# A decoder layer on one core: the third stage sums and transposes its weighted values in PSUM by identity matmuls

### What does this kernel compute?

```python
def _mha(x, Wqkv, bqkv, Wo, bo):
    S, B, _ = x.shape            # S = 4 here, B = 512
    hd = D // H
    qkv = x @ Wqkv.T + bqkv
    q, k, v = jnp.split(qkv, 3, axis=-1)
    to_heads = lambda t: t.reshape(S, B, H, hd).transpose(1, 2, 0, 3)
    q, k, v = (to_heads(q), to_heads(k), to_heads(v))
    scores = jnp.einsum('bhqd,bhkd->bhqk', q, k) * (1.0 / np.sqrt(hd))
    att = jax.nn.softmax(scores, axis=-1)
    o = jnp.einsum('bhqk,bhkd->bhqd', att, v)
    o = o.transpose(2, 0, 1, 3).reshape(S, B, D)
    return o @ Wo.T + bo
...
y = _layer_norm(x + _mha(x, Wqkv, bqkv, Wo, bo), g1, be1)
z = _layer_norm(y + _moe(y, Wg, W1, b1, W2, b2), g2, be2)
```

### What was edited?

The two additions over the four weighted values are removed. Each of the four weighings now signals by itself and writes to a buffer of its own, `weighed`, instead of `prod`. TensorE takes each 128x128 block of weighted values as the stationary operand of a matmul against the identity, and accumulates the four values of a query in PSUM, which leaves their sum transposed: 32 matmuls a round where there were 8 transposes. Both column halves of a query are done before the next query. VectorE's scores no longer wait for the last addition, its weighing waits until the blocks of the round before have been read.

```diff
--- before.py
+++ after.py
@@ -182,7 +182,7 @@
         sc = sb("sc", [P, TPB, B, B, HC], ctx=ctx_c)
         scm = sb("scm", [P, TPB, B, HC], ctx=ctx_c)
         scs = sb("scs", [P, TPB, B, HC], ctx=ctx_c)
-        o_c = sb("o_c", [P, 2, B, D], ctx=ctx_c)
+        weighed = sb("weighed", [P, B, B, D], ctx=ctx_c)
         oT_c = sb("oT_c", [P, KT, S], ctx=ctx_c)
         yT_c = sb("yT_c", [P, KT, S], ctx=ctx_c)
         lg = sb("lg", [P, NT, E], ctx=ctx_c)
@@ -277,7 +277,7 @@
         c_qkv_ps, c_qkv = sem("c_qkv_ps"), sem("c_qkv")
         c_prod, c_sc, c_max, c_exp_in, c_exp = sem("c_prod"), sem("c_sc"), sem("c_max"), sem("c_exp_in"), sem("c_exp")
         c_sum, c_inv, c_att = sem("c_sum"), sem("c_inv"), sem("c_att")
-        c_av, c_half, c_o = sem("c_av"), sem("c_half"), sem("c_o")
+        c_av = sem("c_av")
         c_otr, c_oT, c_proj, c_sumr, c_cen, c_y = sem("c_otr"), sem("c_oT"), sem("c_proj"), sem("c_sumr"), sem("c_cen"), sem("c_y")
         c_ytr, c_yT, c_lg, c_lg_out, c_arg = sem("c_ytr"), sem("c_yT"), sem("c_lg"), sem("c_lg_out"), sem("c_arg")
 
@@ -1059,8 +1059,6 @@
 
                 def scores_c(p):
                     v.wait_ge(c_qkv, 6 * p + B)
-                    if p > 0:
-                        v.wait_ge(c_o, p)
                     for s in range(B):
                         last = v.tensor_tensor(prod[:, s, :, :], qkv[:, p, :, D:2 * D],
                                                qkv[:, p, s, 0:D].unsqueeze(1).broadcast_to([P, B, D]), ALU.mult)
@@ -1089,17 +1087,13 @@
                 def weigh_all(p):
                     v.wait_ge(c_qkv, 6 * p + 6)
                     v.wait_ge(c_att, p + 1)
+                    if p > 0:
+                        v.wait_ge(c_otr, KT * p)
                     for s in range(B):
-                        last = v.tensor_tensor(prod[:, s, :, :].rearrange("p k (h d) -> p k h d", h=HC),
-                                               qkv[:, p, :, 2 * D:3 * D].rearrange("p k (h d) -> p k h d", h=HC),
-                                               sc[:, p, s, :, :].unsqueeze(3).broadcast_to([P, B, HC, DC]), ALU.mult)
-                    last.then_inc(c_av, 1)
-                    v.wait_ge(c_av, p + 1)
-                    v.tensor_tensor(prod[:, :, 0:2, :], prod[:, :, 0:2, :], prod[:, :, 2:4, :], ALU.add).then_inc(c_half, 1)
-                    if p >= 2:
-                        v.wait_ge(c_otr, KT * (p - 1))
-                    v.wait_ge(c_half, p + 1)
-                    v.tensor_tensor(o_c[:, p % 2, :, :], prod[:, :, 0, :], prod[:, :, 1, :], ALU.add).then_inc(c_o, 1)
+                        v.tensor_tensor(weighed[:, s, :, :].rearrange("p k (h d) -> p k h d", h=HC),
+                                        qkv[:, p, :, 2 * D:3 * D].rearrange("p k (h d) -> p k h d", h=HC),
+                                        sc[:, p, s, :, :].unsqueeze(3).broadcast_to([P, B, HC, DC]), ALU.mult)\
+                            .then_inc(c_av, 1)
 
                 def out_c(p):
 
@@ -1524,15 +1518,18 @@
                             last.then_inc(c_qkv_ps, 1)
 
                 def project_o(p):
-                    pe.wait_ge(c_o, p + 1)
                     if p == 0:
                         pe.wait_ge(c_uT, 3 * KT)
                     else:
                         pe.wait_ge(c_lg_out, p)
-                    for k in range(KT):
-                        for t in range(B):
-                            last = pe.transpose(ps[:, 6 + k, t * P:(t + 1) * P], o_c[:, p % 2, t, k * P:(k + 1) * P], ident[:, :])
-                        last.then_inc(c_otr, 1)
+                    for t in range(B):
+                        pe.wait_ge(c_av, p * B + t + 1)
+                        for c in range(KT):
+                            for k in range(B):
+                                last = pe.matmul(ps[:, 6 + c, t * P:(t + 1) * P], weighed[:, t, k, c * P:(c + 1) * P],
+                                                 ident[:, :], start=k == 0, stop=k == B - 1)
+                            if t == B - 1:
+                                last.then_inc(c_otr, 1)
                     pe.wait_ge(c_oT, p * KT + KT)
                     for t in range(B):
                         for k in range(KT):
```

### What did one profiled run look like?

The page is one execution under the profiler, slowest core; times in us unless marked ns, Lnnn a source line. Parts: engine busy times, 40 slices in busy tenths (PEclk is TensorE's granted clock), DMA queues, the critical chain, the costliest instruction groups (busy, mean ns, idle before and its releaser), DMA issues.

```text
span 2612.3 us, 34910 instructions
## 1 busy us (share of the span) xinstructions
PE 2139.7 (82%) x11246; PEld 1415.1 (54%) x11246; DVE 1480.6 (57%) x2174; ACT 1278.3 (49%) x2324; POOL 696.0 (27%) x747
## 2 busy tenths in 40 slices
PE   3438777738999999999999999999999997747881
PEld 2226565625565565565565565565565564537881
DVE  3876777744664664664664664664664666920015
ACT  1226666625565565565565565565565562202220
POOL 1233434332232232232232232232232231022223
PEclk8668999968999999999999999999999998858995
DMA  1000000010110110110110110100110101017882
GB/s 54 0 0 0 0 0 0 0 55 25 43 35 26 44 34 26 43 36 26 46 32 26 46 32 26 46 33 26 46 32 26 49 6 54 1 43 272 289 286 87
DMA packets 75273, 127.38 MB, mean 49 GB/s; under 512 B 7664, under 2 KB 59504, under 8 KB 69360
## 3 DMA queue, kind: packets, MB, share of 16 engines
q1 hardware_dynamic: 67088, 71.52, 8.8%
q0 software_dynamic: 8160, 55.54, 6.0%
HBM read 116.82 MB, written 10.22 MB: 49 GB/s over the span
## 4 chain that ended last, share of the span: by engine, by line
PE 52%; DVE 20%; issue 12%; ACT 9%; DMA 3%; POOL 2%; SPq 1%; DVEq 1%; POOLq 0%; ACTq 0%
PE ps L1420 13%; PE ps L1393 11%; PE ps L1368 9%; PE ps L1471 5%; ACT prob_a L636 3%; PE ps L1615 3%; ACT q_dup L706 3%; DVE q_dup L984 3%; DMA ys<-sorted_y 2%; DVE k_st L994 2%; DVE nmax L961 2%; PE ps L1480 2%; DVE nmax_a L902 2%; PE ps L1331 2%; PE ps L1312 2%
## 5 line engine op out<-in xcount | busy, mean ns | idle before, releaser
L513 POOL TENSOR_SCALAR prob<-prob,rinv 128x1536 f32<-128x1536 f32 x256 | 396.2, 1548 | 1169.7 <-DVE rinv L966 1169.7
L1393 PE MATMUL ps<-k_st,q_dup 128*128 128x512 f32 x1536 | 464.9, 421 | 63.5 <-DVE k_st L994 51.6
L687 ACT ACTIVATE prob<-ps,nmax 128x1536 f32<-128x1536 f32 x256 | 394.8, 1542 | 204.8 <-DVE nmax L961 204.8
L961 DVE TENSOR_REDUCE nmax<-ps 128x1 f32<-128x1536 f32 x256 | 447.9, 1750 | 74.3 <-PE ps L1393 58.2
L1420 PEld LDWEIGHTS ps<-ident,prob 128*128 128x128 f32 x3072 | 361.8, 141 | 188.7 <-issue 100.5
L1420 PE MATMUL ps<-ident,prob 128*128 128x128 f32 x3072 | 445.1, 277 | 10.4 <-ACT probT L698 8.3
L698 ACT ACTIVATE probT<-ps 128x512 f32<-128x512 f32 x512 | 288.5, 595 | 316.3 <-PE ps L1420 316.2
L1471 PE MATMUL ps<-probT,v_b 128*64 128x512 f32 x1536 | 343.9, 597 | 0.0
L976 DVE COPY probT<-ps 128x512 f32<-128x512 f32 x256 | 177.0, 691 | 279.8 <-PE ps L1420 279.8
L1393 PEld LDWEIGHTS ps<-k_st,q_dup 128*128 128x128 f32 x1536 | 260.8, 190 | 137.3 <-DVE k_st L994 69.1
L984 DVE SCALAR_TENSOR_TENSOR q_dup<-ps,q_dup 64x512 fp32r<-64x512 f32 x128 | 88.1, 688 | 246.1 <-ACT q_dup L706 243.1
(11 more groups left out here) (205 smaller groups left out, 2805.1 us busy)
## 6 DMA issues: line engine op xcount, KB each, us to landing
memT<-in_ctxT SPq DMA_DIRECT2D x32, 1024.0 KB, 5.8
wq_s<-in_b_wq SPq DMA_DIRECT2D x32, 128.0 KB, 2.2
wk_s<-in_b_wk SPq DMA_DIRECT2D x32, 128.0 KB, 2.3
wm_s<-in_b_wm SPq DMA_DIRECT2D x32, 128.0 KB, 2.5
wv_s<-in_b_wv SPq DMA_DIRECT2D x32, 128.0 KB, 5.7
wo_s<-in_b_wo SPq DMA_DIRECT2D x32, 128.0 KB, 2.1
sorted_y<-zeros SPq DMA_DIRECT2D x1, 2944.0 KB, 11.0
ys<-sorted_y SPq DMA_DIRECT2D x23, 128.0 KB, 3.2
```

The lines of the kernel that those rows point to most:

```text
L513: g.tensor_scalar(prob[:, u % NPROB, :], prob[:, u % NPROB, :], rinv[:, u:u + 1], 1.0, ALU.mult, ALU.mult)\
L687: a.activation(prob[:, u % NPROB, :], ps[:, 3 * (u % 2):3 * (u % 2) + 3, :], ACT.Exp, bias=nmax[:, u:u + 1], accum_out=rsum[:, u:u + 1]).t ...
L961: v.tensor_reduce(nmax[:, u:u + 1], ps[:, 3 * (u % 2):3 * (u % 2) + 3, :] .rearrange("p a n -> p (a n)"), AX, ALU.max, negate=True).then_i ...
L1393: last = pe.matmul(ps[:, 3 * (u % 2) + c, :], q_dup[:, h, part, qt * P:(qt + 1) * P], k_st2[:, h, c * 512:(c + 1) * 512], start=part == 0, ...
```

### How long did it take before?

| what | value |
|---|---|
| time, median of 3 runs (lowest, highest) | 2617.55 us (2609.8, 2618.82) |
| the profiled execution's own time, and its span | 2614.14 us, 2612.3 us |
| busy over the span: PE, DVE, ACT, POOL | 82%, 57%, 49%, 27% |
| mean granted TensorE clock | 0.929 of full speed |
| third stage, from its first VectorE work to the last step of the router's choice | 2176.2 to 2316.9 us of the span |

### Faster or slower?

Run time went up by 0.79%.

The changed kernel takes 2634.39 us (median of 4 runs, 2631.52 to 2635.98), the kernel before 2613.68 us (median of 4, 2607.26 to 2618.82). The ratio is 1.0079, with a 95% interval of 1.0051 to 1.0108: slower by 0.8%, 20.7 us between the medians. The profiled execution has a span of 2629.7 us and a mean granted clock of 0.931.

A forecast was written before the change was run, and what follows sets the result against it. It took the third stage's chain to move from VectorE to TensorE: 27 us more on TensorE's path, less 5.8 and 3.9 us absorbed, gives +17.5 us, hence 2635 us, range 2626 to 2645.

The forecast's parts named there:

- Its sum for the stage: Third stage: TensorE's path grows 27 us, less 5.8 and 3.9 us absorbed, giving +17.5 us.
- ScalarE's eviction: Third stage, each round: column halves end together, so the first eviction no longer overlaps the second half; about 0.7 us more.
- the two terms for absorbed time: Third stage: 5.8 us of TensorE's waits for the additions and 3.9 us before VectorE came for the first projection, both subtracted.
- the additions are on the path: Third stage: VectorE's additions, 2.29 and 1.22 us a round, 14.0 us over four rounds, lie on the chain of waits.
- an identity matmul costs 0.24 us: Third stage, TensorE: one matmul is two records, 0.24 us; 32 a round take 7.6 us, the transposes 1.5.
- a busier TensorE keeps the clock up elsewhere: Clock gain without a size, set against up to 7 us more if the last round's clock stayed at 0.50.
- TensorE's waits for the additions (5.8 us): Third stage: TensorE waited only 5.8 us in total for VectorE's additions, which can absorb part of its added work.
- VectorE's slack (3.9 us): Third stage, first round: VectorE came for the projection 3.9 us after it ended, which absorbs part of TensorE's added work.
- the matmuls hardly overlap the weighing: Third stage: a round's first matmuls could start under the weighing, but TensorE is still busy, so little overlaps; no size.
- The strongest case for the other side: Third stage: identity matmuls stream at the transposes' rate, mostly hidden under the weighing; about 2606 us, no chance of its own.

### Why was the prediction right?

The change makes the kernel slower, 2634.39 us against 2613.68, because TensorE, which was close to being the limit of the third stage, got the additions' work in a dearer form: 35.1 us of identity matmuls in place of 6.1 us of transposes, by which the stage grew from 118.8 to 135.7 us. With the two additions put back on VectorE beside the matmuls the stage stayed at 135.74 us (135.71 without them), and with one of four identity matmuls left it fell to 115.29 us. So the number of matmuls is the cost, and VectorE's 14.0 us of additions are worth nothing once they are there. The prediction said 2635 us (2626 to 2645) and slower; the direction and the mechanism held. That its number lies 0.6 us from the measured one is in part luck. Its sum for the stage, 17.5 us against 16.9, had five terms off that cancel: the matmuls 4.7 us too cheap, ScalarE's eviction 2.8 us too dear, a faster projection of 5.2 us not counted, and the two terms for absorbed time 1.6 and 1.5 us too large. It also started from 2617.55 us, 3.9 us above the later median of the kernel before, which stood in for 3.1 us that arose behind the stage.

Point by point:

- **That the additions are on the path and 14.0 us of VectorE's work go away.** Right for the kernel before: VectorE's busy time in the stage fell from 100.5 to 86.5 us. But not all of it could be gained: with the additions gone and only 8 identity matmuls a round, the stage was 3.5 us shorter than before, not 14. Behind the residual sum stands TensorE's fixed order of qkv, logits and projection, and VectorE waited there 19.9 us instead of 8.6; the 8 matmuls in place of the transposes took a part as well (11.3 against 6.1 us over four rounds). An estimate of what the removal alone is worth is the 6.6 us by which TensorE's waits for VectorE fell, in the changed kernel and in this one alike (4.2 and 2.4 us, below). A kernel without the additions and with the transposes kept was not run.
- **That an identity matmul costs 0.24 us.** Too little for three rounds of four. In the first of the stage's four rounds, at the full clock, 64 records took 7.41 us, 0.23 us a matmul. In the other rounds they took 9.04, 9.04 and 9.56 us, as the clock was granted only in part; all 128 took 35.1 us, 0.27 each, where the prediction's price gives 30.4.

```profile
2212.60:2220.10 7.50, 7.41 (x64) 7.22 (x64) 6.04 (x4) 0.72 (x2) 0.00 (x0) 1.00 0.01 2
...
2243.20:2252.30 9.10, 9.04 (x64) 8.85 (x64) 2.99 (x3) 0.70 (x2) 0.00 (x0) 0.81 0.00 0
```

  These rows are two stretches of the changed kernel, each one round's identity matmuls; the column with 1.00 and 0.81 is the granted clock.
- **That ScalarE's eviction loses its overlap, 0.7 us a round.** Wrong: this term is nil. The last block's first column half is signalled four matmuls before the second, and ScalarE evicts it meanwhile. Between the last identity matmul and the projection lay 0.78 us in every round, against 0.78 to 0.92 in the kernel before.
- **That a busier TensorE keeps the clock up elsewhere.** This stood in a half sentence without a number. It was 5.2 us: the projection fell from 20.1 to 14.9 us. In the last round it took 5.73 us at a mean clock of 0.64 before the change and 3.72 us at 1.00 after it. In the main the half-clock stretch moved: it now lies in the identity matmuls, whose 35.1 us would be 29.6 if all four rounds had run like the first. No long run of matmuls was needed for it, as three of the four projections took 3.72 us with 8 identity matmuls a round too, and one of four before the change.
- **That TensorE's waits for the additions (5.8 us) and VectorE's slack (3.9 us) absorb a part.** Right in kind. TensorE's waits ahead of these blocks fell by 4.2 us, since 1.6 us for ScalarE's evictions took their place. The slack that counts is the 2.4 us between the end of the third round's projection and the residual sum that reads it, from which on VectorE waits for TensorE and TensorE for VectorE in turn, not the first round's 3.9. TensorE's next wait for VectorE's normalized rows shows it, 9.13 us before the change and 6.72 us after:

```profile
2284.26 1.97 PE L1549 MATMUL ps<-ident,y_sb 128*128 128x128 f32 x8 [9.13 <-DVE y_sb L1121]
```

```profile
2293.73 1.97 PE L1546 MATMUL ps<-ident,y_sb 128*128 128x128 f32 x8 [6.72 <-DVE y_sb L1115]
```

- **That the matmuls hardly overlap the weighing.** Right, there was no overlap at all: in the first two rounds the weighing ended at 2209.1 and 2236.6 us, and the matmuls began at 2212.68 and 2243.21 us, behind TensorE's earlier work; in the last round at 2299.1 and 2300.25 us.

With the measured terms of TensorE's path: 29.0 (35.1 less 6.1) - 5.2 - 4.2 - 2.4 = 17.2 us, and the stage grew by 16.9; most of the rest is 0.3 us less wait for ScalarE ahead of the projections (3.1 against 3.4). A further 3.1 us of the kernel's loss were in no term: the matmuls that count the experts' rows, right behind the stage, took 14.1 us in place of 11.0, at half clock all through.

The strongest case for the other side was that matmuls by the identity stream at the transposes' rate. At the full clock 8 transposes took 1.09 us, 0.14 us each, and a matmul 0.23 us, so each block costs 1.7 times as much, and there are four times as many. The Trainium skill (Perfetto Trace Analysis, section "Transposes") says to do a transpose as a transpose and not as a standard matmul; these rows agree. The Trainium skill (Perfetto Trace Analysis, section "Identifying the Most-Contended Engine") takes the engine with the highest occupancy as the one to optimize first. Here that was VectorE, 100.5 of 118.8 us. The runs agree that it was on the path, but relieving it by 14.0 us shortened the stage by only 3.5 us with 8 matmuls a round and lengthened it by 16.9 us with 32.

### What carries over to other kernels?

Before work is moved from a busy engine to a second one, count which of the second one's waits for the first will really shrink, and not how much idle time it has in all. Here TensorE was idle for some 32 of 119 us in the stage and waited 21.6 us for VectorE (5.8 us for the sums, 15.8 us for normalized rows), but only 6.6 us of this could take the new work; the rest of the 29.0 us, less what the clock gave back, made the stage longer. An fp32 sum folded into a transpose replaces one cheap transpose by as many full matmuls as there are terms: here two VectorE additions of 3.5 us became 7.4 to 9.6 us of TensorE, in place of transposes of 1.1 to 2.0 us. To learn whether removed work was worth anything, put it back beside its replacement: an unchanged time says that the limit has moved.

### What did the runs show that was not expected?

The matmuls that count the experts' rows, the same in every kernel, took 11.03 and 11.05 us (VectorE's wait for them) in the kernel before and with one of four matmuls, and 14.14 us in the three others (the changed kernel, the one with the additions put back, the one with one addition kept). In the first two the clock rose for some 3.5 us in the middle of the count (0.91 on average over four us), in the others it stayed at 0.50. Two stretches of that count, the kernel before and the one with the additions put back:

```profile
2320.00:2324.00 4.00, 4.00 (x35) 4.00 (x34) 0.00 (x0) 0.00 (x0) 0.00 (x0) 0.91 0.00 0
```

```profile
2337.00:2341.00 4.00, 4.00 (x21) 4.00 (x20) 0.00 (x0) 0.00 (x0) 0.00 (x0) 0.50 0.00 0
```

In four microseconds 35 records ran in one and 21 in the other. What goes with it in all five traces is the last projection, some 15 us earlier: where it ran mostly at half clock (5.73 and 5.82 us) the clock rose in the count, where it had the full clock (3.72 us) it did not. Between them TensorE did the same work with the same waits for VectorE. Why the one goes with the other no run here tells, nor whether one causes the other; it was not tried. The last projection and the wait for the count in the kernel before, where the clock rose, and in the changed kernel, where it did not:

```profile
2296.12 5.73 PE L1539 MATMUL ps<-wo_c,oT_c 128*128 128x256 f32 x16 [0.78 <-ACT oT_c L763]
...
2327.94 0.17 DVE L1169 COPY r_cnt<-ps 128x8 f32<-128x8 f32 x1 [11.03 <-PE ps L1587]
```

```profile
2310.59 3.72 PE L1536 MATMUL ps<-wo_c,oT_c 128*128 128x256 f32 x16 [0.78 <-ACT oT_c L763]
...
2343.53 0.17 DVE L1163 COPY r_cnt<-ps 128x8 f32<-128x8 f32 x1 [14.14 <-PE ps L1584]
```

So a change in one stage went with 3.1 us more in work right behind it, which the change did not touch.
